# A convolution, attention and expert layer on one core: combine indices made a chunk ahead, gathers that wait for their quarter's sums, and a router product that waits for the counts' reading

## The chip, the core and the metric

The kernel runs on one core of one Trainium2 chip. Its engines are TensorE (PE in the profile; PEld is its weight load), VectorE (DVE), ScalarE (ACT), GpSimd (POOL) and SyncE (SP). Each runs its own list of instructions in order; they meet at semaphores only. The metric is the device time of one execution in microseconds (us), the median of several runs.

## The reference

The input x is 4 images of 256 channels and 64 x 64 points, all in fp32. Layer 0 is a deformable 3 x 3 convolution with normalization and a residual. Layer 1 works on 16384 tokens of 256 channels (4 images of 4096): shifted-window attention, then a mixture of experts. What the change touches is the latter:

```
logits = tokens @ router_w.T
probs = softmax(logits)
rw, re = top_k(probs, 2);  rw = rw / max(rw.sum(-1), 1e-12)
combine = zeros((N, 8)).at[arange(N)[:, None], re].set(rw)
out = tokens
for e in range(8):
    h = gelu(tokens @ w1[e] + b1[e])
    out = out + combine[:, e:e + 1] * (h @ w2[e] + b2[e])
```

So each token's output is the token itself plus two expert rows, each with its gate.

## The kernel before

A first stage (to about 1740 us) does the convolution. The change lies in the second, the token stage. It works in chunks of 512 tokens (four quarters of 128, index u; 32 chunks, 8 to an image) and in 50 steps. Step i does the attention of chunk i (i up to 31), routes chunk i - 1 (steps 1 to 32), runs nine expert tiles of chunk m = i - 9 (steps 9 to 40; slots 0 to 8 of the step, with the last outputs in step 41), and combines chunk c = i - 18 (steps 18 to 49). An image's first chunk is routed in another place of the step than the other chunks (steps 8, 16, 24, 32).

**Routing.** PE multiplies the turned tokens with the router's weights (L1915, into the PSUM bank pf, 128 to 159), as the last work of a step. In the next step DVE takes these logits, finds the two chosen experts of each token, and PE counts how many tokens before each one chose the same expert (`count_before`, L1793 to L1798, into pf 0 to 71). DVE's `places` reads the counts (L1385, L1386), works out each token's two rows in the experts' buffers, keeps them in row_hist and writes scat_idx (L1403), by which POOL scatters the tokens (L1143). The last of its operations raises the semaphore placed.

**Experts.** SP loads the tokens and weights of each tile (L1068, L1069), PE turns (pt), multiplies (ph), multiplies again (py), DVE adds the bias into one of four buffers ys (L1367), and SP stores these to results (L1075), eight tiles behind.

**Combine.** Four operations of DVE (L1623, L1627, L1631, L1633) turn row_hist into cidx, the rows of results in which a chunk's expert outputs lie. They stand at the start of the step, and raise cidx_ready. POOL waits for it and issues eight gathers (L1183), two for each quarter (k = 0, 1), into got. SP loads the chunk's tokens into acc (L1104), once the chunk before has been turned out. After slot 4 DVE adds: for all four quarters first k = 0 (L1658, waits for that quarter's two gathers), then k = 1 (L1662, raises acc_done). PE turns acc in two halves into pf (`turn_out`, L1698), ACT copies each half to final (L1304), and SP stores it.

The bank pf is shared by counts, logits and turned output. That is why the router's product waits for placed and, in steps that combine, for the copies of the turned output; and why `turn_out` waits for placed in a step in which an image begins.

## Time and profile before

| | |
|---|---|
| median of 3 runs | 3906.96 us (3903.76 to 3908.46) |
| the profiled execution's own time | 3905.79 us |
| its span, first to last instruction | 3903.6 us |
| PE, busy share of the span | 83% |
| DVE | 74% |
| POOL | 51% |
| ACT | 44% |

The busy shares are averages over stages with different limits. A timeline row gives the start, the duration, the engine, the line and the operation (out<-in, shapes, how many); what stands in square brackets is how long the engine sat idle before it, and what ended that. Matmul records can be missing here and there.

### The profile page before, as it was taken

The numbers are of one execution on the slowest core, as the hardware profiler recorded it, in microseconds if no ns is written. First come the engines' busy times: TensorE is split into PE (matmuls) and PEld (weight loads), VectorE is DVE, ScalarE is ACT, GpSimd is POOL, SyncE is SP. The second block draws the span as 40 slices with busy tenths as digits, with TensorE's granted clock in tenths as the row PEclk, the third lists the DMA queues.
The fourth block names the chain that finished last, engine by engine and source line by source line (L and its number), as shares of the span: only waits on it lengthen the run. The fifth ranks groups of instructions, "written<-read, shape, count | busy, mean of one in ns | idle before, by whom it ended". The sixth has DMA issues, their size and how long they took to land.

```text
span 3903.6 us, 70706 instructions
## 1 busy us (share of the span) xinstructions
PE 3257.7 (83%) x21394; PEld 2522.8 (65%) x21394; DVE 2898.1 (74%) x7338; ACT 1733.2 (44%) x3521; POOL 1988.5 (51%) x1974
## 2 busy tenths in 40 slices
PE   5899889998999888876777699998999899967741
PEld 2667667766777666654555577776777677756631
DVE  3988998999898999974777677766777687752222
ACT  2555555554555555542333244443445344433310
POOL 2666666666666766752333433334444544442234
PEclk9999999999999999997888799998999899989975
DMA  6999999999999999972111244435555555557754
GB/s 227 401 410 411 391 392 411 411 401 374 411 411 406 407 402 400 404 298 91 55 55 55 94 145 139 143 122 158 179 176 178 166 183 163 168 162 224 232 177 135
DMA packets 454653, 992.02 MB, mean 254 GB/s; under 512 B 76340, under 2 KB 253940, under 8 KB 453128
## 3 DMA queue, kind: packets, MB, share of 16 engines
q0 software_dynamic: 192000, 675.39, 44.7%
q1 hardware_dynamic: 262280, 312.11, 25.3%
q8 instruction: 179, 2.93, 0.3%
q14 instruction: 194, 1.59, 0.1%
HBM read 825.79 MB, written 161.52 MB: 253 GB/s over the span
## 4 chain that ended last, share of the span: by engine, by line
PE 21%; DVE 15%; issue 5%; ACT 4%; POOL 4%; SPq 3%; DMA 2%; ACTq 0%; DVEq 0%; POOLq 0%
PE ga L1777 3%; PE ph L1715 3%; PE fa L1767 3%; PE py L1724 3%; PE ga L1884 3%; PE pf L1915 2%; DVE ln_stats L1478 2%; POOL got L1183 2%; PE ga L1871 1%; DVE prob L1555 1%; DMA results<-ys 1%; DVE place L1387 1%; PE fa L1698 1%; DVE prob L1548 1%; DVE top L1547 1%
## 5 line engine op out<-in xcount | busy, mean ns | idle before, releaser
L351 POOL DMA_INDIRECT rows<-table,idx_all x1152 | 1100.9, 956 | 596.5 <-DVE mixed_sb L523 350.3
L684 PE MATMUL ps_conv<-sampled,weights 128*128 128x256 f32 x4608 | 1092.7, 380 | 0.0
L523 DVE SCALAR_TENSOR_TENSOR ps_acc<-rows,wts_all,ps_acc 128x256 f32<-128x256 f32 x2304 | 955.4, 481 | 137.3 <-ACT ps_acc L379 112.0
L684 PEld LDWEIGHTS ps_conv<-sampled,weights 128*128 128x128 f32 x4608 | 832.8, 191 | 89.7
L379 ACT ACTIVATE ps_acc<-rows,wts_all 128x256 f32<-128x256 f32 x1152 | 534.4, 476 | 620.4 <-DMA rows<-table,idx_all 440.1
L671 PE MATMUL ps_turn<-ident,mixed_sb 128*128 128x128 f32 x2304 | 370.3, 283 | 153.2 <-DVE mixed_sb L523 140.5
L523 DVE SCALAR_TENSOR_TENSOR mixed_sb<-rows,wts_all,ps_acc 128x256 f32<-128x256 f32 x1152 | 497.9, 473 | 0.0
L671 PEld LDWEIGHTS ps_turn<-ident,mixed_sb 128*128 128x128 f32 x2304 | 253.3, 141 | 345.6 <-DVE mixed_sb L523 298.3
L1155 POOL TENSOR_TENSOR ln_rs<-ln_var,c_power 128x4 f32<-128x4 f32 x64 | 65.8, 1028 | 692.2 <-DVE ln_var L1484 692.1
L1183 POOL DMA_INDIRECT got<-results,cidx x256 | 252.4, 986 | 294.2 <-DVE cidx L1633 223.0
L1724 PE MATMUL py<-w,hid_t 128*128 x1152 | 314.2, 396 | 95.5 <-DVE ys L1367 51.2
L386 ACT ACTIVATE sampled<-ps_turn 128x512 f32<-128x512 f32 x576 | 335.0, 582 | 121.3 <-PE ps_turn L671 120.7
L1143 POOL DMA_INDIRECT slots<-ctok,scat_idx x256 | 264.5, 1033 | 166.6 <-DVE scat_idx L1403 98.2
L1367 DVE TENSOR_TENSOR ys<-py,b 128x256 f32<-128x256 f32 x288 | 121.4, 422 | 304.6 <-PE py L1724 156.5
L1715 PE MATMUL ph<-xs_t,w 128*128 128x128 f32 x2304 | 318.5, 283 | 33.0 <-ACT hid_t L1233 33.0
L1715 PEld LDWEIGHTS ph<-xs_t,w 128*128 128x128 f32 x2304 | 291.1, 198 | 42.2 <-issue 42.1
L1724 PEld LDWEIGHTS py<-w,hid_t 128*128 128x128 f32 x1152 | 202.4, 196 | 126.6 <-issue 109.9
L1233 ACT ACTIVATE hid_t<-ph,b 128x128 f32<-128x128 f32 x576 | 180.3, 363 | 175.3 <-PE ph L1715 153.1
L1749 PE MATMUL fa<-nrm_t,wqk 128*128 128x512 f32 x512 | 235.5, 603 | 25.2 <-ACT qt L1250 14.2
L1225 ACT ACTIVATE xs_t<-pt 128x256 f32<-128x256 f32 x288 | 110.3, 383 | 181.1 <-PE pt L1698 180.4
L1749 PEld LDWEIGHTS fa<-nrm_t,wqk 128*128 128x128 f32 x512 | 96.6, 192 | 130.2 <-issue 93.8
L1777 PE MATMUL ga<-kdiag,qt 128*64 128x256 f32 x1024 | 170.5, 487 | 0.8 <-DVE prob L1548 0.8
(187 smaller groups left out, 4434.6 us busy)
## 6 DMA issues: line engine op xcount, KB each, us to landing
w<-in_w SPq DMA_DIRECT2D x288, 256.0 KB, 3.3
xs<-slots SPq DMA_DIRECT2D x288, 128.0 KB, 2.1
results<-ys SPq DMA_DIRECT2D x288, 128.0 KB, 3.1
table<-tok SPq DMA_DIRECT2D x68, 512.0 KB, 8.7
rows<-table,idx_all POOLq DMA_INDIRECT x1152, 11.6
raw<-in_x SPq DMA_DIRECT2D x8, 2048.0 KB, 11.1
conv_raw<-conv_sb SPq DMA_DIRECT2D x32, 512.0 KB, 7.8
firsts<-first SPq DMA_DIRECT2D x32, 512.0 KB
```

The lines of the kernel that those rows point to most:

```text
L351: pool.indirect_dma_start(rows[:, g % RING, :], None, tables[b], bass.IndirectOffsetOnAxis(idx_all[:, par, r, j, q, t:t + 1], 0))\
L379: act.activation(ps_acc[:, g % (2 * ACCS), :], rows[:, g % RING, 0:C], ACT.Copy, scale=wts_all[:, par, r, j, q, t, 0:1]).then_inc(scaled, 1)
L386: act.activation(sampled[:, pair % FILES, :, :].rearrange("p h n -> p (h n)"), ps_turn[:, pair % TURNS, :], ACT.Copy).then_inc(filed, 1)
L523: ins = dve.scalar_tensor_tensor(mixed_sb[:, g % (2 * MIX), :] if corner == CORNERS - 1 else ps_acc[:, g % (2 * ACCS), :], rows[:, g % RIN ...
L671: last = pe.matmul(ps_turn[:, pair % TURNS, at:at + P], mixed_sb[:, g % (2 * MIX), h * P:(h + 1) * P], ident[:, :], is_transpose=True, sta ...
L684: last = pe.matmul(ps_conv[:, s % 2, m, :], weights[:, t, h, m * P:(m + 1) * P], sampled[:, pair % FILES, h, :], start=(t == 0 and h == 0 ...
L1143: pool.indirect_dma_start(slots, bass.IndirectOffsetOnAxis(scat_idx[:, par, k, u:u + 1], 0), tok[:, par, u, :], None).then_inc(scattered[p ...
L1183: pool.indirect_dma_start(got[:, k, u, :], None, results[c // IMG_CHUNKS % KEPT], bass.IndirectOffsetOnAxis(cidx[:, par, k * SUBS + u:k * ...
L1715: last = pe.matmul(ph[:, f * P:(f + 1) * P], w1[:, r, h, f * P:(f + 1) * P], xs_t[:, (par + t + 1) % 2, h, :], start=(h == 0), stop=(h == ...
L1724: last = pe.matmul(py[:, 0:C], hid_t[:, (par + t) % 2, f, :], w2[:, f, e, :], start=(f == 0), stop=(f == HALVES - 1))
L1749: last = pe.matmul(fa[:, n, :], wqk[:, h, cols], nrm_t[:, h, :], start=(h == 0), stop=(h == HALVES - 1))
L1777: last = pe.matmul(ga[64 * side:64 * side + 64, u % 2, g * 256:g * 256 + 256], qt[:, g, cols], kdiag[:, g, :, cols], start=True, stop=True)
```

## The change

There are four edits. (1) The four operations that make cidx become a function, `combine_index(c)`, which DVE calls after slot 4, ahead of the sums, for chunk c + 1; for chunk 0 it is called there too. (2) POOL's gathers of a quarter also wait until acc_done says that this quarter of the chunk before is summed; before, this followed from the place of cidx behind the sums. (3) The sums go by quarter: k = 1 of quarter u - 1 behind k = 0 of quarter u. (4) A new semaphore, ranks_read, is raised by the operation that reads the counts last (L1386); the router's product, and `turn_out` where an image begins, wait for it and no longer for placed.

```diff
--- before.py
+++ after.py
@@ -931,6 +931,7 @@
         comb_ready = sem("comb_ready")
 
         ranked = sem("ranked")
+        ranks_read = sem("ranks_read")
         place_order = sem("place_order")
         placed = sem("placed")
         scattered = [sem(f"scattered{i}") for i in range(2)]
@@ -1179,9 +1180,10 @@
                         all_results(c // IMG_CHUNKS + 1)
                     pool.wait_ge(cidx_ready, c + 1)
                     for u in range(SUBS):
+                        at_least(pool, acc_done, (c - 1) * SUBS + u + 1)
                         for k in range(TOP_K):
                             pool.indirect_dma_start(got[:, k, u, :], None, results[c // IMG_CHUNKS % KEPT],
-                                                    bass.IndirectOffsetOnAxis(cidx[:, par, k * SUBS + u:k * SUBS + u + 1], 0))\
+                                                    bass.IndirectOffsetOnAxis(cidx[:, c % 2, k * SUBS + u:k * SUBS + u + 1], 0))\
                                 .then_inc(got_in[u], 16)
                 if att and has_front(i):
                     add_bo(i + 1, 1 - par)
@@ -1383,7 +1385,7 @@
                 dve.wait_ge(ranked, i + 1)
                 before_ = pf[:, 0:SUBS * E].rearrange("p (u e) -> p u e", e=E)
                 chained(dve.tensor_tensor(place[:, :, :], before_, over_u(filled[:, :]), ALU.add))
-                dve.tensor_tensor(filled[:, :], filled[:, :], pf[:, 64:64 + E], ALU.add)
+                dve.tensor_tensor(filled[:, :], filled[:, :], pf[:, 64:64 + E], ALU.add).then_inc(ranks_read, 1)
                 chained(dve.tensor_tensor(place[:, :, :], place[:, :, :], over_u(region[:, img % 2, :]), ALU.add))
                 chained(dve.tensor_tensor(place[:, :, :], place[:, :, :], sel[:, :, :], ALU.mult))
                 dve.tensor_reduce(high[:, :], place[:, :, :], AX_X, ALU.max)
@@ -1562,6 +1564,22 @@
                 backed(i, dve.tensor_tensor(flat, ga_all, flat, ALU.add))
                 norm_stats(1, i, res[:, par, :, :], backed)
 
+            def combine_index(c):
+                which, image = c, c // IMG_CHUNKS
+
+                mine = (P, TOP_K * SUBS, E)
+                ins = dve.tensor_tensor(region_of[:, :, :], row_hist[:, which, :].unsqueeze(2).broadcast_to(mine),
+                                        region[:, image % 2, :].unsqueeze(1).broadcast_to(mine), ALU.is_ge)
+                ins.then_inc(cidx_order, 1)
+                dve.wait_ge(cidx_order, 3 * c + 1)
+                dve.tensor_tensor(region_of[:, :, :], region_of[:, :, :],
+                                  shrink[:, image % KEPT, :].unsqueeze(1).broadcast_to(mine), ALU.mult)\
+                   .then_inc(cidx_order, 1)
+                dve.wait_ge(cidx_order, 3 * c + 2)
+                dve.tensor_reduce(shift_by[:, :], region_of[:, :, :], AX_X, ALU.add).then_inc(cidx_order, 1)
+                dve.wait_ge(cidx_order, 3 * c + 3)
+                dve.tensor_tensor(cidx[:, c % 2, :], row_hist[:, which, :], shift_by[:, :], ALU.subtract)\
+                   .then_inc(cidx_ready, 1)
             def routed_on(i, ins):
                 ins.then_inc(route_order, 1)
                 dve.wait_ge(route_order, rorder.next(i))
@@ -1616,22 +1634,6 @@
                     if exp:
                         expert_slot(m, t, m % 2, who)
 
-                if com:
-                    which, image = c, c // IMG_CHUNKS
-
-                    mine = (P, TOP_K * SUBS, E)
-                    ins = dve.tensor_tensor(region_of[:, :, :], row_hist[:, which, :].unsqueeze(2).broadcast_to(mine),
-                                            region[:, image % 2, :].unsqueeze(1).broadcast_to(mine), ALU.is_ge)
-                    ins.then_inc(cidx_order, 1)
-                    dve.wait_ge(cidx_order, 3 * c + 1)
-                    dve.tensor_tensor(region_of[:, :, :], region_of[:, :, :],
-                                      shrink[:, image % KEPT, :].unsqueeze(1).broadcast_to(mine), ALU.mult)\
-                       .then_inc(cidx_order, 1)
-                    dve.wait_ge(cidx_order, 3 * c + 2)
-                    dve.tensor_reduce(shift_by[:, :], region_of[:, :, :], AX_X, ALU.add).then_inc(cidx_order, 1)
-                    dve.wait_ge(cidx_order, 3 * c + 3)
-                    dve.tensor_tensor(cidx[:, par, :], row_hist[:, which, :], shift_by[:, :], ALU.subtract)\
-                       .then_inc(cidx_ready, 1)
                 if routes:
                     take_logits(i - 1)
                 if att:
@@ -1651,16 +1653,23 @@
                 if routes:
                     route(i - 1)
                 slot(4)
+                if com and c == 0:
+                    combine_index(0)
+                if com and c + 1 < STEPS:
+                    combine_index(c + 1)
                 if com:
                     dve.wait_ge(acc_in, (c + 1) * 16)
-                    for u in range(SUBS):
-                        dve.wait_ge(got_in[u], (c + 1) * 32)
-                        dve.scalar_tensor_tensor(acc[:, u, :], got[:, 0, u, :], gate_hist[:, c, u:u + 1], acc[:, u, :],
-                                                 ALU.mult, ALU.add).then_inc(acc_half, 1)
-                    for u in range(SUBS):
-                        dve.wait_ge(acc_half, c * SUBS + u + 1)
-                        dve.scalar_tensor_tensor(acc[:, u, :], got[:, 1, u, :], gate_hist[:, c, SUBS + u:SUBS + u + 1],
-                                                 acc[:, u, :], ALU.mult, ALU.add).then_inc(acc_done, 1)
+                    for u in range(SUBS + 1):
+                        if u < SUBS:
+                            dve.wait_ge(got_in[u], (c + 1) * 32)
+                            dve.scalar_tensor_tensor(acc[:, u, :], got[:, 0, u, :], gate_hist[:, c, u:u + 1],
+                                                     acc[:, u, :], ALU.mult, ALU.add).then_inc(acc_half, 1)
+                        if u > 0:
+                            v = u - 1
+                            dve.wait_ge(acc_half, c * SUBS + v + 1)
+                            dve.scalar_tensor_tensor(acc[:, v, :], got[:, 1, v, :],
+                                                     gate_hist[:, c, SUBS + v:SUBS + v + 1],
+                                                     acc[:, v, :], ALU.mult, ALU.add).then_inc(acc_done, 1)
                 if routes and new_image:
                     places(i - 1, 1 - par, (i - 1) // IMG_CHUNKS)
                 if front:
@@ -1830,7 +1839,7 @@
                     at_least(pe, out_kept, c * 2 + v)
                     if routes:
 
-                        pe.wait_ge(placed if new_image else route_in, i)
+                        pe.wait_ge(ranks_read if new_image else route_in, i)
                     for h in range(HALVES):
                         for u in (2 * v, 2 * v + 1):
                             at = h * 256 + (u % 2) * P
@@ -1909,7 +1918,7 @@
                     if com:
                         pe.wait_ge(out_kept, (c + 1) * 2)
                     if routes:
-                        pe.wait_ge(placed, i)
+                        pe.wait_ge(ranks_read, i)
                     for u in range(SUBS):
                         for h in range(HALVES):
                             last = pe.matmul(pf[:, 128 + u * E:128 + (u + 1) * E], tok_t[:, h, u * P:(u + 1) * P],
```

PE at the end of a step with experts: the second product of slot 8 (py), the router's product (pf), the scores of the next step (ga). Before:

```order
L996 TENSOR_LOAD words [waits y_kept,hid_kept]
L996 ISA x2
L1724 REGISTER_ALU
L1724 ISA
L1724 MATMUL py<-w2,hid_t 128x256
L1915 MATMUL pf<-wr,tok_t 128x8 [waits placed,n2_kept]
L1915 MATMUL pf<-wr,tok_t 128x8 x7
L1777 MATMUL ga<-kdiag,qt 64x256 [waits n2_kept,k_kept_dve,k_kept_act]
```

The same place now:

```order
L997 TENSOR_LOAD words [waits y_kept,hid_kept]
L997 ISA x2
L1733 REGISTER_ALU
L1733 ISA
L1733 MATMUL py<-w2,hid_t 128x256
L1924 MATMUL pf<-wr,tok_t 128x8 [waits ranks_read,n2_kept]
L1924 MATMUL pf<-wr,tok_t 128x8 x7
L1786 MATMUL ga<-kdiag,qt 64x256 [waits n2_kept,k_kept_dve,k_kept_act]
```

Nothing moved on PE; the product's wait names another semaphore. The other place is DVE in step 18, the first that combines, from the fourth expert slot (ys) over the sums (acc) to keep_v (vdiag). Before, the indices of chunk 0 stand 52 rows ahead of these rows:

```order
L1367 TENSOR_TENSOR ys<-py,b 128x256
L1658 SCALAR_TENSOR_TENSOR acc<-got,gate_hist,acc 128x256 [waits got_in0,acc_in]
L1658 SCALAR_TENSOR_TENSOR acc<-got,gate_hist,acc 128x256 [waits got_in1]
L1658 SCALAR_TENSOR_TENSOR acc<-got,gate_hist,acc 128x256 [waits got_in2]
L1658 SCALAR_TENSOR_TENSOR acc<-got,gate_hist,acc 128x256 [waits got_in3]
L1662 SCALAR_TENSOR_TENSOR acc<-got,gate_hist,acc 128x256 [waits acc_half] x4
L1515 TENSOR_TENSOR vdiag<-fa,bv 64x16x32 [waits v_ready]
```

Now:

```order
L1581 TENSOR_TENSOR cidx<-row_hist,shift_by 128x8 [waits cidx_order]
L1571 TENSOR_TENSOR region_of<-row_hist,region 128x64
L1575 TENSOR_TENSOR region_of<-region_of,shrink 128x64 [waits cidx_order]
L1579 TENSOR_REDUCE shift_by<-region_of 128x8 [waits cidx_order]
L1581 TENSOR_TENSOR cidx<-row_hist,shift_by 128x8 [waits cidx_order]
L1665 SCALAR_TENSOR_TENSOR acc<-got,gate_hist,acc 128x256 [waits got_in0,acc_in]
L1665 SCALAR_TENSOR_TENSOR acc<-got,gate_hist,acc 128x256 [waits got_in1]
L1670 SCALAR_TENSOR_TENSOR acc<-got,gate_hist,acc 128x256 [waits acc_half]
L1665 SCALAR_TENSOR_TENSOR acc<-got,gate_hist,acc 128x256 [waits got_in2]
L1670 SCALAR_TENSOR_TENSOR acc<-got,gate_hist,acc 128x256 [waits acc_half]
L1665 SCALAR_TENSOR_TENSOR acc<-got,gate_hist,acc 128x256 [waits got_in3]
L1670 SCALAR_TENSOR_TENSOR acc<-got,gate_hist,acc 128x256 [waits acc_half] x2
```

The first row is the end of chunk 0's indices, the next four are chunk 1's; in later steps there is one such set, and before the first sum there. The second operation of a quarter now follows the first of the next. On POOL the eight gathers, which waited once for cidx_ready, now come in four pairs:

```order
L1185 DMA got<-results0,cidx 128x256 [waits acc_done,cidx_ready]
L1185 DMA got<-results0,cidx 128x256
L1185 DMA got<-results0,cidx 128x256 [waits acc_done]
L1185 DMA got<-results0,cidx 128x256
L1185 DMA got<-results0,cidx 128x256 [waits acc_done]
L1185 DMA got<-results0,cidx 128x256
L1185 DMA got<-results0,cidx 128x256 [waits acc_done]
L1185 DMA got<-results0,cidx 128x256
```

Their place among POOL's other work (between the sum with x and the sum with the output's bias) is the same.

## Rows read from the trace of the kernel before

**Rows 1.** The page: the chain that ended last, its shares by engine.

```profile
PE 21%; DVE 15%; issue 5%; ACT 4%; POOL 4%; SPq 3%; DMA 2%; ACTq 0%; DVEq 0%; POOLq 0%
```

**Rows 2.** Who waited for whom on PE: us in total, times, longest.

```profile
PE pf L1698 <- DVE acc L1662: 115.9, 17, 14.9
...
PE pf L1915 <- DVE scat_idx L1403: 43.1, 25, 2.6
PE ph L1715 <- ACT hid_t L1233: 33.0, 34, 1.5
```

**Rows 3.** Timeline of PE, the router's product in steps 0 and 3.

```profile
1840.36 3.59 PE L1915 MATMUL pf<-wr,tok_t 128*128 128x8 f32 x16 [1.11 <-ACT tok_t L1345]
...
1978.38 3.55 PE L1915 MATMUL pf<-wr,tok_t 128*128 128x8 f32 x16 [2.59 <-DVE scat_idx L1403]
```

**Rows 4.** Timeline of PE and ACT at the end of step 21.

```profile
2922.04 2.07 PE L1915 MATMUL pf<-wr,tok_t 128*128 128x8 f32 x16 [1.50 <-DVE scat_idx L1403]
2924.04 3.45 PE L1777 MATMUL ga<-kdiag,qt 128*64 128x256 f32 x16
...
2918.60 1.02 ACT L1345 ACTIVATE tok_t<-ga 128x1024 f32<-128x1024 f32 x1 [2.35 <-PE ga L1698]
```

**Rows 5.** Timeline of DVE in the same place.

```profile
2917.88 0.16 DVE L1386 TENSOR_TENSOR filled<-filled,pf 128x8 f32<-128x8 f32 x1
...
2921.73 0.16 DVE L1403 TENSOR_SCALAR scat_idx<-both 128x4 int32<-128x4 f32 x1
```

**Rows 6.** Windows (start:end, us, busy PE, PEld, DVE, ACT, POOL, granted clock, DMA); PE timelines of two other steps.

```profile
2924.00:2927.40 3.40, 3.40 (x17) 1.91 (x17) 1.42 (x6) 0.00 (x0) 2.49 (x4) 0.55 0.47 169
...
2433.60 2.00 PE L1777 MATMUL ga<-kdiag,qt 128*64 128x256 f32 x16
...
2271.61 1.91 PE L1698 MATMUL ga<-ident,ctok 128*128 128x128 f32 x8 [0.15 <-DVE ctok L1489]
```

**Rows 7.** Timeline of DVE in step 18.

```profile
2712.32 0.22 DVE L1623 TENSOR_TENSOR region_of<-row_hist,region 128x64 f32<-128x64 f32 x1
...
2713.09 0.17 DVE L1633 TENSOR_TENSOR cidx<-row_hist,shift_by 128x8 int32<-128x8 f32 x1
...
2746.28 1.67 DVE L1662 SCALAR_TENSOR_TENSOR acc<-got,gate_hist,acc 128x256 f32<-128x256 f32 x4
...
2752.40 1.23 DVE L1562 TENSOR_TENSOR res<-ga,res 128x1024 f32<-128x1024 f32 x1 [1.49 <-PE ga L1884]
```

**Rows 8.** Timeline of POOL in the steps that only combine.

```profile
3780.04 0.95 POOL L1183 DMA_INDIRECT got<-results,cidx  x1 [5.70 <-DVE cidx L1633]
...
3794.70 0.95 POOL L1183 DMA_INDIRECT got<-results,cidx  x1 [4.94 <-DVE cidx L1633]
...
3803.45 0.95 POOL L1183 DMA_INDIRECT got<-results,cidx  x1 [0.30 <-issue]
...
3883.58 0.95 POOL L1183 DMA_INDIRECT got<-results,cidx  x1 [4.94 <-DVE cidx L1633]
```

**Rows 9.** Timelines of DVE and PE in the second of these rounds.

```profile
3801.45 0.48 DVE L1658 SCALAR_TENSOR_TENSOR acc<-got,gate_hist,acc 128x256 f32<-128x256 f32 x1 [7.02 <-DMA got<-results,cidx]
...
3806.19 0.48 DVE L1658 SCALAR_TENSOR_TENSOR acc<-got,gate_hist,acc 128x256 f32<-128x256 f32 x1 [2.01 <-DMA got<-results,cidx]
3806.59 1.66 DVE L1662 SCALAR_TENSOR_TENSOR acc<-got,gate_hist,acc 128x256 f32<-128x256 f32 x4
...
3809.41 1.09 PE L1698 MATMUL pf<-ident,acc 128*128 128x128 f32 x4 [0.78 <-ACT final L1304]
```

**Rows 10.** DMA issues, 3780 to 3895 us: count, KB each, median us to landing.

```profile
acc<-firsts SPq DMA_DIRECT2D x8, 512.0 KB, 4.3
```

**Rows 11.** Timeline of SP's queue behind the last expert tiles.

```profile
3763.90 0.43 SPq L1104 DMA_DIRECT2D acc<-firsts  x1
```

**Rows 12.** The chain in time, steps 35 and 36: landings of two result stores.

```profile
3603.46 3.40 DMA results<-ys
...
3615.59 5.42 DMA results<-ys
```

## The prediction

> **What bounds the kernel now.** I read the page's chain first, then who waits for whom on PE, then single stretches of the timeline. The chain [rows 1] has PE at 21% and DVE at 15% as the largest shares: no engine is full throughout, so each stage has to be read by the wait that ends last in it. The change touches the token stage alone (from about 1740 us; the convolution before it is the same text). On PE two waits there belong to lines of the change [rows 2]: 43.1 us before the router's product (L1915), which waited for DVE to write the scatter indices, in 25 steps; and 115.9 us before the output turn (L1698), which waited for the combine sums.
>
> The stage has 50 steps of three kinds. Steps 1 to 7 have no experts. There the router's product comes 2.59 us late [rows 3]; in step 0, where it waits for no placing, it waited 1.11 us for ACT's copy of the turned tokens instead. In steps 9 to 31 the expert tiles fill PE and the wait is mostly 1.50 us [rows 4]. ACT's copy in that step was done at 2918.60 + 1.02 = 2919.62, before PE was free (2922.04 - 1.50 = 2920.54), so nothing but DVE's scatter indices held PE. The reading of the counts, L1386, ended at 2917.88 + 0.16 = 2918.04; the last scatter index, L1403, at 2921.89 [rows 5]. In steps 41 to 49 only the combine is left and each chunk is one serial loop [rows 8, 9]: eight gathers on POOL, landing, sums, then the next indices. From 3780.04 to 3883.58 it went round seven times, 14.79 us each.
>
> **Part 1, the router's product waits for the counts' reading.** No instruction is added; an increment moves from L1403 to L1386, 3.85 us earlier. In steps 1 to 7 the next bound is ACT's copy, as in step 0: 2.59 - 1.11 = 1.48 us, seven times, 10.4 us. In the other 18 recorded waits (43.1 - 7 x 2.59 = 25.0 us) PE and ACT are ready, so I count all of it. What follows starts from the product: the scores on PE, DVE's shift of them (which has waited for PE), and by way of these the exponentials. DVE itself does not become late: it is through its 1.5 us of normalizing and waits for the scores. Together 35.4 us. The wait cannot come later than before, so there is no loss here; if a third of it turns up at PE's next wait for hid_t [rows 2], it is 24.
>
> **The clock.** Behind the wait and the sixteen tiny router matmuls the granted clock fell: 0.55 of full speed over 2924.00 to 2927.40 [rows 6], which is mostly the 1.2 GHz level, and the first scores took 3.45 us there [rows 4] against 2.00 for the same sixteen in a step where the clock stayed at 2.4 GHz [rows 6]. So up to 1.45 us in each of 18 steps, 26 us, could come back, and nothing must: in step 9, which shows no wait before L1915, the low clock fell on the token transposes ahead of it, 1.91 us for eight matmuls [rows 6]. I take 10, nearer to nothing, because the tiny matmuls of the router and of the counting stay. The Trainium skill ("TensorE: Matmul & The Clock Gate", HAM oscillation) says that idle gaps between bursts of matmuls put the array back to half rate, so that taking gaps away keeps it at full rate. By that rule alone it would be the whole 26 and not 10; step 9 speaks against all of it, and it is the fourth rival.
>
> **Part 2, the last nine chunks.** Indices are there a chunk ahead, and a quarter's two gathers wait only for that quarter's sums of the chunk before. POOL then issues 8 x 1.25 us (8.75 from the first to the last gather, 3794.70 to 3803.45, and one more 1.25) = 10.0 us per chunk. The other loop runs through the accumulators, which are loaded only when the chunk before is turned out: 8.75, landing 2.74 (3803.45 to 3806.19), the last quarter's three operations 0.48 + 0.41 + 0.41 = 1.30 [rows 9], turn 0.13 + 1.09, load 4.3 [rows 10], three operations to the first finished quarter 1.30, release 0.26: 19.9 us over two chunks, 9.9 each. With the slowest load that adds about half a us a chunk. Both loops and their friction: I take 10.2. Upper bound 11.8: the first quarter's sum came 5.5 us after its last gather (3795.95 by the 1.25 steps, 3801.45), when accumulators and output were under way, not 2.74; 2.8 more in the two-chunk loop and in the first quarter. The lower bound is POOL's 10.0. Seven rounds: 7 x (14.79 - 10.2) = 32.1 (21 to 33.5).
>
> Ahead of them, the gathers of the first combine-only chunk no longer wait for DVE to drain the experts. Its accumulator load stays where it is, at 3763.90 [rows 11], lands at 3768.2, the first quarter is summed 1.30 later, POOL starts the next gathers 0.26 after: 3769.8 instead of 3780.04, 10.2 us. At the end the second half is turned 1.30 + 0.13 after the last landing instead of 3.22 (3806.19 to 3809.41 [rows 9]): 1.8. Part 2 gives 44.1 us, bounds 32 to 46.
>
> **Part 3, what it costs.** In step 18 the first chunk's indices now stand behind the fourth expert slot, just ahead of the sums that need their gathers; before, they were at the step's start [rows 7] and the gathers were hidden. POOL waits for them with its gathers, and DVE waits for the gathers with everything behind: keep_v, the fifth slot, the second normalization; PE waits for keep_v before it turns x. Working: DVE is there at 2744.70, indices 0.94 (2712.32 to 2713.26), release 0.26, eight gathers 8.75, landing 2.74, three operations 1.30: 2758.7, where the sums had ended at 2746.28 + 1.67 = 2747.95. Of the 10.8 us, 1.49 lie in DVE's wait before L1562 [rows 7]; 9.3 remain, and PE comes out of it idle, so I take 10 (9 to 13), once.
>
> In steps 19 to 31 the four index operations (0.94) move from the step's start to its middle, where the same 1.49 of waiting covers them; without that cover they would cost 13 x 0.94 = 12. Step 24 has the tile table there and pays 0.9. In steps 32 to 40 the first half's sums are ready 0.94 - 0.41 later for the output turn, nine times, at most 4.8; SP's queue and the landing of the results bound half of these steps, so 2. Step 32 wins 0.8, since its placing follows the sums and the last quarter needs three operations instead of five behind its landing. All this: -2 (-8 to +1).
>
> **Sum.** 35.4 + 10 + 44.1 - 10 - 2 = 77.5 us. The profiled execution took 3905.8 us (span 3903.6); the median of the runs is 1.2 above it. 3907.0 - 77.5 = 3829.5, so 3830.
>
> **Rivals.**
> 1. The forecast: 3830, its own range 3813 to 3848, chance 0.52.
> 2. The router's gain is taken back by PE's next waits, hid_t above all (33.0 us, 34 times [rows 2]), or by a low clock that falls elsewhere. For it: the waits are short and close together. Against: the chain to hid_t starts at the scores, which come earlier too. Then part 1 and the clock together give about 10: 3907 - 10 - 44 + 12 = 3865, range 3850 to 3880. Chance 0.18.
> 3. Part 2 does not overlap as it says: the quarter's gathers wait in fact for the accumulators' load, and with output and gathers on the same queues the round is 11.8 to 13: 11 to 20 us less, 3841 to 3850. For it: the 5.5 us landing. Against: the last quarter, which closes the loop, is issued 4.8 us behind the load. Chance 0.15. The Trainium skill ("DMA: Bandwidth & Descriptors", Issuing engines are not separate DMA queues) says that transfers of all issuing engines share the same sixteen DMA engines and interleave; the 5.5 against 2.74 agrees. By that rule alone the gathers of every round would be slow and the upper bound, 11.8, would hold.
> 4. The clock comes back wholly: 16 us more, 3814. Chance 0.08.
> 5. Slower. In steps 32 to 40 a chunk's gathers now run right behind the sums, in the middle of the step, beside the experts' result stores instead of at its start. Such a store landed in 3.40 us alone and in 5.42 under other traffic [rows 12], and the ring of result buffers puts stores on the chain. If all 81 stores there took 2.02 more, that is 164 us; it decides from 38 stores on (77.5 / 2.02); with all that are not slow already (about 50) 101, so 3931. Against it: the gathers move the same bytes as before and three or four stores a step already met them. Chance 0.04.
> The remaining 0.03 is no change, several small losses at once.
>
> About 0.2% (8 us) is what a measurement of this kernel can tell from no change. Faster 0.93, within it 0.03, slower 0.04. The range of 8 in 10: the forecast's own and most of cases 2, 3 and 4, 3808 to 3868.
>
> **What would show it.** Router: no wait before its product on DVE in steps 9 to 31, and about 1.1 us on ACT in steps 1 to 7; if step length there stays at 51.7 us, part 1 is wrong. Clock: the first scores at 2.0 us in about a third of the steps that had 3.4. Combine-only rounds: POOL's gathers without a gap at 10.0 to 10.5 us a chunk; gaps before the first quarter mean the accumulators' loop. Step 18: one DVE wait of some 11 us for the gathers and a long PE wait before x is turned; if it is absent, I have misread the order. Steps 32 to 40: as long as before within 0.5 us each; a us or more longer would mean rival 5.

## The result and the profile after

The changed kernel takes 3881.66 us (median of 7 runs, 3869.56 to 3890.27) against 3906.96: ratio 0.9925, 95% interval 0.9912 to 0.9937. It is faster by 25 us, where 77 were predicted, and lies outside the range of 3808 to 3868. Its profiled execution took 3873.93 us, 31.9 less than that of before and 7.7 under the median; the places below are in this one.

The lengths of the stages, taken from the PE timeline (start of the router's product in one step to its start in a later one; "rest" is from step 31's product to the end of the span), with the experiments told of further down. The last column is the busy time of DVE's 64 softmax divisions.

| kernel | median, us | steps 1-8 | 9-17 | 18 | 19-31 | rest | divisions |
|---|---|---|---|---|---|---|---|
| before | 3906.96 | 383.1 | 487.4 | 53.6 | 694.3 | 444.9 | 86.0 |
| after | 3881.66 | 386.4 | 482.2 | 65.8 | 690.8 | 401.8 | 127.0 |
| e1 router only | 3890.30 | 386.4 | 482.2 | 50.9 | 681.5 | 442.2 | 119.8 |
| e2 combine only | 3877.96 | 383.2 | 487.4 | 66.3 | 695.2 | 400.9 | 84.4 |
| e3 after, add early | 3821.35 | 372.7 | 471.6 | 62.8 | 666.5 | 406.5 | 78.7 |
| e4 after, first indices early | 3857.71 | 383.8 | 481.4 | 50.9 | 692.8 | 401.5 | 125.9 |
| e5 before, add early | 3908.81 | 382.5 | 487.7 | 51.7 | 696.4 | 442.0 | 80.5 |
| e6 router and add early | 3845.13 | 371.3 | 472.8 | 49.7 | 665.2 | 440.5 | 78.5 |
| e7 = e3 and e4 | 3811.68 | 372.2 | 476.8 | 48.8 | 667.0 | 406.4 | 78.4 |
| e8 = e7, two accumulators | 3802.76 | 373.1 | 471.6 | 49.8 | 666.8 | 395.4 | 78.4 |
| e9 after, short add | 3799.72 | 372.6 | 466.3 | 62.2 | 653.4 | 404.9 | 81.1 |
| e10 = e8, light tail | 3799.34 | 372.7 | 471.7 | 49.8 | 665.9 | 393.7 | 78.7 |
| e11 = e8, add second | 3815.52 | 372.3 | 480.3 | 48.4 | 679.0 | 390.4 | 78.8 |
| e12 = e8, add third | 3781.98 | 372.1 | 473.2 | 48.6 | 654.6 | 390.3 | 78.4 |

From before to after: 4.2 us are lost ahead of step 0's product (the same text; this start lies between 1838.9 and 1846.9 in the runs here), 3.3 in steps 1 to 8, 12.2 in step 18; 5.2 are won in steps 9 to 17, 3.5 in 19 to 31, and 43.1 in the rest. Sum, unrounded, -32.0. The rest brought in sum what was expected of it. The attention steps, where 45 us were expected, brought 5.4 beside step 18.

The page of the profile after, the chain by engine and DVE's and PE's busy time; and who waited for whom on PE (us in total, times, longest), to be held against [rows 1, 2]:

```profile
PE 3260.6 (84%) x21394; PEld 2535.3 (65%) x21394; DVE 2936.8 (76%) x7338; ACT 1734.7 (45%) x3521; POOL 1985.8 (51%) x1974
...
PE 23%; DVE 13%; issue 5%; ACT 4%; POOL 4%; SPq 3%; DMA 2%; ACTq 0%; DVEq 0%; POOLq 0%
```

```profile
PE pf L1707 <- DVE acc L1670: 87.4, 22, 9.2
...
PE ph L1724 <- ACT hid_t L1235: 38.2, 34, 1.5
...
PE ga L1707 <- DVE prob L1550: 22.3, 13, 4.3
...
PE ga L1707 <- DVE prob L1557: 20.0, 9, 2.9
...
PE fa L1707 <- DVE vdiag L1517: 13.2, 2, 10.4
```

The router's wait for the scatter indices, 43.1 us in [rows 2], is gone; what is left are waits for ACT's copy in steps 0 to 8, 10.0 us (2.2 before). PE's timeline after, at the ends of steps 3 and 21, shows that the first link did what was forecast:

```profile
1982.41 3.58 PE L1924 MATMUL pf<-wr,tok_t 128*128 128x8 f32 x16 [1.11 <-ACT tok_t L1347]
...
2939.89 1.85 PE L1924 MATMUL pf<-wr,tok_t 128*128 128x8 f32 x16
2941.66 2.00 PE L1786 MATMUL ga<-kdiag,qt 128*64 128x256 f32 x16
```

In step 3 it waits 1.11 us for ACT's copy instead of 2.59 [rows 3]; in step 21 it does not wait and the first scores take 2.00 us instead of 3.45 [rows 4]. Behind the products of steps 9 to 30 the first scores took more than 3 us in 18 of 22 cases before, in 2 of 22 after. And yet a step is hardly shorter. DVE's busy time is up by 38.7 us (2898.1 before) with the same 7338 instructions. One group has it all, the softmax division, in which DVE multiplies the exponentials by the inverse of their sum (groups by line and form, busy and mean ns of one; before, then after):

```profile
L1555 DVE TENSOR_TENSOR prob<-prob,inverse 128x1024 f32<-128x1024 f32 x64 | 86.0, 1344 | 2.2
```

```profile
L1557 DVE TENSOR_TENSOR prob<-prob,inverse 128x1024 f32<-128x1024 f32 x64 | 127.0, 1984 | 2.2
```

What follows the product of step 21, that is step 22, on DVE and POOL, before and then after (below, also PE):

```profile
2935.13 1.23 DVE L1555 TENSOR_TENSOR prob<-prob,inverse 128x1024 f32<-128x1024 f32 x1
...
2931.88 0.96 POOL L1143 DMA_INDIRECT slots<-ctok,scat_idx  x1 [0.30 <-issue]
2932.85 2.38 POOL L1136 TENSOR_TENSOR xl<-xl,yl 128x1024 f32<-128x1024 f32 x1
```

```profile
2951.43 3.89 DVE L1557 TENSOR_TENSOR prob<-prob,inverse 128x1024 f32<-128x1024 f32 x1
...
2950.88 0.96 POOL L1144 DMA_INDIRECT slots<-ctok,scat_idx  x1 [0.30 <-issue]
2951.87 2.36 POOL L1137 TENSOR_TENSOR xl<-xl,yl 128x1024 f32<-128x1024 f32 x1
...
2955.24 1.27 DVE L1547 SCALAR_TENSOR_TENSOR prob<-ga,bias 128x512 f32<-128x512 f32 x2
...
2957.80 1.23 DVE L1550 TENSOR_TENSOR prob<-prob,top 128x1024 f32<-128x1024 f32 x1
...
2959.08 1.09 PE L1707 MATMUL ga<-ident,prob 128*128 128x128 f32 x8 [1.50 <-DVE prob L1550]
```

POOL adds the convolution's output to the input tokens of chunk i+2 (xl) behind the eight scatters, which start at the scatter indices, and these did not move: in step 3 the last of them starts 0.31 us ahead of the router's product before and 1.17 behind it after, and these 1.48 us are just what the product gained. Before, the division of step 22 began 0.10 us before that add ended. Now DVE is there earlier, meets the add from its beginning, and ends 1.09 us after it (2955.32 against 2954.23). Of the 62 divisions of steps 1 to 31, 25 overlap the add after, and each ends 1.09 to 1.13 us behind its end, however early it began; the other 37 took at most 1.26. Before, 14 overlapped and ended 1.09 to 1.21 behind it, but four of them lost 1.25 us by that, four 0.44 and six nothing. The router's gain is turned into waiting inside a DVE instruction, which no wait view shows. The second half of the scores (L1547 to L1550) stands behind that division on DVE, so PE sees it further down as a wait for the softmax (22.3 us on L1550 and 20.0 on L1557; the same lines of before, L1548 and L1555, had 4.9 and 12.8).

### The profile page after: what moved, and what is told of

Same layout as the page of the kernel before. It is cut to its first block, busy times and chain, and to the rows that moved or that the text cites. A ratio compares the mean times of both kernels' runs of the same rounds, so it can differ in the third digit from the quotient of the medians.

```text
span 3871.6 us, 70737 instructions
## 1 busy us (share of the span) xinstructions
PE 3260.6 (84%) x21394; PEld 2535.3 (65%) x21394; DVE 2936.8 (76%) x7338; ACT 1734.7 (45%) x3521; POOL 1985.8 (51%) x1974
## 4 chain that ended last, share of the span: by engine, by line
PE 23%; DVE 13%; issue 5%; ACT 4%; POOL 4%; SPq 3%; DMA 2%; ACTq 0%; DVEq 0%; POOLq 0%
PE ph L1724 4%; PE py L1733 3%; PE fa L1776 3%; PE ga L1893 2%; DVE prob L1557 2%; PE ga L1786 2%; PE ga L1707 2%; PE pf L1924 2%; PE ga L1880 2%; DVE ln_stats L1480 1%; POOL got L1185 1%; POOL slots L1144 1%; DVE prob L1550 1%; DVE top L1549 1%; DVE total L1555 1%
## 5 line engine op out<-in xcount | busy, mean ns | idle before, releaser
L1156 POOL TENSOR_TENSOR ln_rs<-ln_var,c_power 128x4 f32<-128x4 f32 x64 | 65.8, 1028 | 684.1 <-DVE ln_var L1486 684.1
L1733 PE MATMUL py<-w,hid_t 128*128 x1152 | 322.2, 404 | 83.9 <-DVE ys L1369 64.7
L1724 PE MATMUL ph<-xs_t,w 128*128 128x128 f32 x2304 | 329.0, 289 | 38.2 <-ACT hid_t L1235 38.2
L1144 POOL DMA_INDIRECT slots<-ctok,scat_idx x256 | 260.1, 1016 | 165.7 <-DVE scat_idx L1405 97.3
L1724 PEld LDWEIGHTS ph<-xs_t,w 128*128 128x128 f32 x2304 | 301.0, 204 | 47.9 <-issue 47.6
L650 PE MATMUL ps_off<-padded,woff 128*32 128x512 f32 x1152 | 148.6, 610 | 5.9 <-DVE padded L463 5.9
## 6 DMA issues: line engine op xcount, KB each, us to landing
rows<-table,idx_all POOLq DMA_INDIRECT x1152, 11.8
```

What stands on the lines that cost most here:

```text
L1144: pool.indirect_dma_start(slots, bass.IndirectOffsetOnAxis(scat_idx[:, par, k, u:u + 1], 0), tok[:, par, u, :], None).then_inc(scattered[p ...
L1724: last = pe.matmul(ph[:, f * P:(f + 1) * P], w1[:, r, h, f * P:(f + 1) * P], xs_t[:, (par + t + 1) % 2, h, :], start=(h == 0), stop=(h == ...
L1733: last = pe.matmul(py[:, 0:C], hid_t[:, (par + t) % 2, f, :], w2[:, f, e, :], start=(f == 0), stop=(f == HALVES - 1))
```

## The experiments

All ratios stand against the kernel before in runs on the same chip; its median lay between 3907.0 and 3909.3 us, so a difference of two other kernels is uncertain by some 2 us. One theory goes through all runs: **port** (the name is explained in the last section), that DVE's division cannot run beside POOL's add and the add's place takes the router's gain back. Its rivals are named with each run.

**e1**, the router's wait alone: of the change this kernel has only the new increment on the reading of the counts and PE's two waits for it.

> The kernel before with the router's wait alone changed (edit 4); the combine is that of before. Port theory: the router starts 1.5 us earlier but the eight scatters on POOL still start at the scatter indices, and POOL's add of the next tokens behind them holds the same time; DVE's division of the softmax now meets that add and waits for its end. Steps 1 to 31 keep their length within 0.5 us, and the kernel is 0 to 10 us faster: 3897 to 3907. Rival, combine theory: the router's gain is there (35 to 45 us, so 3862 to 3872) and it is the combine's new order in DVE's middle of the step that takes it back in the changed kernel.

Measured 3890.3 (ratio 0.9960, 0.9946 to 0.9973), 17 less than before. Neither number was met, but the table speaks for the port theory: with the old combine the router brings 17 and not 45, and steps 1 to 17 are those of the changed kernel to 0.1 us. The divisions rise by 34 us without any of the combine's edits:

```profile
L1556 DVE TENSOR_TENSOR prob<-prob,inverse 128x1024 f32<-128x1024 f32 x64 | 119.8, 1872 | 2.2
```

**e2**, the combine alone: the changed kernel with PE's two waits on `placed`.

> The changed kernel, but the router's product waits for the scatter indices again, so only the combine part is new. Port theory: nearly all of the gain of the changed kernel is here: 43 from the tail and the last steps less 12 for step 18, so about 31 less than before: 3870 to 3882, equal to the changed kernel within 10 us. Combine theory: the attention steps lose some 35 to 40 us by the combine, so 3905 to 3915.

Measured 3877.96 (0.9921, 0.9908 to 0.9935): the combine theory is out as it stood. By itself the combine, with its four index operations in DVE's middle, costs steps 19 to 31 0.9 us in all (695.2 against 694.3). The changed kernel's gain is the combine's; with it, the router's new wait adds nothing. One thing is left of that theory: with the router's wait changed in both, steps 19 to 31 are 9.3 us longer with the new combine (690.8) than with the old (e1, 681.5), and their divisions take 58.1 us against 51.1. With the add moved the difference is 1.3 (e3 666.5, e6 665.2). So the combine's new order costs something, but nearly all of it by the same meeting.

**e3**, the changed kernel with the add moved:

```diff
-                if att and has_input(i):
-                    add_x(i + 2, par)
+                if i == 0:
+                    add_x(2, par)
 ...
                         inverse_root(0, i + 2)
+                    if has_input(i + 1):
+                        add_x(i + 3, 1 - par)
                     if not new_image:
                         scatter(i - 1, 1 - par)
```

> The changed kernel with POOL's add of the tokens of chunk i+2 ahead of the eight scatters instead of behind them. Port theory: the add then runs beside DVE operations that have one input in PSUM or only one input, the division takes 1.23 us everywhere instead of up to 3.9, and the router's gain comes out: 25 to 40 us less than the changed kernel, 3842 to 3857. Rival, clock theory: what the router gains goes into low clock elsewhere whatever POOL does: the same as the changed kernel within 8 us, 3874 to 3890.

Measured 3821.35 (0.9777, 0.9763 to 0.9790), 60 less than the changed kernel, more than expected. No division overlaps the add any more. The clock theory is out: with the add moved, no low clock elsewhere takes the gain back. The add now runs beside DVE's four normalizing operations, and these pay something (mean 812 ns, 452 in the changed kernel):

```profile
L1493 DVE TENSOR_SCALAR nrm<-xt,ln_mv,ln_rs 128x256 f32<-128x256 f32 x128 | 96.1, 812 | 9.1 <-POOL ln_rs L1156 9.1
L1559 DVE TENSOR_TENSOR prob<-prob,inverse 128x1024 f32<-128x1024 f32 x64 | 78.7, 1230 | 2.2
```

**e4**, the changed kernel with `combine_index(0)` moved from behind the fourth slot to the start of step 18.

> The changed kernel with the first chunk's combine indices made at the start of step 18 (where they stood before) and all others a chunk ahead. If the exposed gathers of step 18 are the whole of that step's 12 us, 10 to 12 us less than the changed kernel: 3868 to 3874. Rival: DVE's place in the step decides, and the stall moves to the next wait: same as the changed kernel, 3876 to 3888.

Measured 3857.71 (0.9874, 0.9859 to 0.9889), 24 less than the changed kernel, twice what was expected. Step 18 itself gives 14.9 (65.8 to 50.9). The other 9 of the medians are not settled: in the two profiled executions 2.5 lie ahead of step 0 and 2.6 in steps 1 to 8, where nothing differs, and the changed kernel's own runs spread over 21 us.

**e5** and **e6**, the kernel before with the add moved as in e3, without and with the router's wait.

> The kernel before, with nothing of the change, and POOL's add of the next tokens ahead of the eight scatters. Port theory: in the trace before, the division already lost 7 us in all to that add (83.6 us busy in 62 divisions, against 76.3 where it is ahead of the scatters), so 0 to 10 less than before: 3897 to 3907. Rival, that the moved add alone is the gain (shorter POOL chain to the gathers, whatever the router does): 40 us or more less than before: 3867 or lower.

> The kernel before with the router's wait changed (edit 4) and POOL's add ahead of the scatters; the combine is that of before. Port theory: router and clock bring what was predicted for them, 45 us, and the 7 of the add: 3850 to 3862. Rival, that the two do not add up: the router brings 17 as it does without the moved add: about 3885.

Measured 3908.81 (1.0002, 0.9992 to 1.0011) and 3845.13 (0.9842, 0.9826 to 0.9859). Alone, the router brings 17 and the add 0; together 64. The expected ranges are missed by 2 us (e5, longer) and 5 us (e6, shorter). Each of the two waits, PE's for the indices and DVE's inside the division, holds the same chain, and only when both are gone does it move freely. Steps 1 to 31 of e6 are 59.4 us shorter than before. The predicted 35.4 for the wait and up to 26 for the clock make 61.4; no run measures the two apart.

**e9**, the changed kernel with the add in its place but short: `xl[:, par, :, 0:64]` and the same columns of the others; the rest of the sum is left out.

> The changed kernel with POOL's add of the next tokens at its place behind the scatters, but over 64 of 512 columns (the rest of the sum is left out, so the tokens are not the reference's); order, waits, scatters and gathers stay. Port theory: the division waits for what is left of the add, so it takes 1.2 to 1.6 us instead of up to 3.9, and the time is that of the early add within 10 us: 3812 to 3832. Rival, that the place of the add in POOL's queue (when the gathers start, what stands behind the scatters) made the difference: the division stays long or the gain stays away, 3860 to 3885.

Measured 3799.72 (0.9719, 0.9703 to 0.9736). Nothing is moved in any queue, and the gain is there: it is how long the add runs beside DVE that costs. An earlier start of the gathers, which stand behind the add on POOL, is not the reason: steps 1 to 17 have no gathers and are shorter than in e3 (838.9 us against 844.3). It went further than e3 since this add also spares the normalizing operations (steps 19 to 31: 653.4 against 666.5):

```profile
L1557 DVE TENSOR_TENSOR prob<-prob,inverse 128x1024 f32<-128x1024 f32 x64 | 81.1, 1268 | 2.2
...
L1137 POOL TENSOR_TENSOR xl<-xl,yl 128x128 f32<-128x128 f32 x32 | 27.0, 843 | 18.4 <-ACT yl L1218 17.8
```

**e7** and **e8**: e3 and e4 together; and on top two accumulators, `acc[:, c % 2]`, each loaded a chunk ahead with a semaphore of its own.

> The changed kernel with the add ahead of the scatters and the first chunk's indices at the start of step 18. Step 18 took 62.8 us with the add alone and 50.9 with the indices alone, so 12 less than the 3821 of the add alone: 3806 to 3813. Rival, that the stall of step 18 hides another wait there: 3818 to 3824.

> The kernel of the run before (add early, first indices early) with two accumulators, each loaded a chunk ahead. If the accumulators' load bounds the combine-only rounds, these go from 11.3 us to POOL's 10.0 to 10.3: 7 to 9 us less in seven rounds, and up to 5 at the first of them, where the load waits behind the result stores: 7 to 14 less than the run before. Rival, landing theory: the quarter's gathers land late by the traffic of gathers and output, and the round stays at 11.1 us or more: less than 3 us gained.

Measured 3811.68 (0.9745, 0.9729 to 0.9762) and 3802.76 (0.9724, 0.9708 to 0.9740). e7 is as expected. e8 gains 9, but not where the load theory said: a round of the tail (from a chunk's first gather to the next chunk's, mean of the last 7) goes from 11.11 to 10.91 us, and 9.2 us lie ahead of the first of them. The wait for the load is gone and one for the gathers' landing stands there. POOL and DVE of e8 in the tail:

```profile
3737.14 0.95 POOL L1188 DMA_INDIRECT got<-results,cidx  x1 [0.88 <-DVE acc L1675]
...
3747.79 0.95 POOL L1188 DMA_INDIRECT got<-results,cidx  x1 [0.87 <-DVE acc L1675]
...
3746.16 0.49 DVE L1670 SCALAR_TENSOR_TENSOR acc<-got,gate_hist,acc 128x256 f32<-128x256 f32 x1 [4.45 <-DMA got<-results,cidx]
```

**e10**, e8 with short stores and loads in its last nine chunks: `cols = SUBS * C if exp else 64` for the accumulator, 32 columns for each of the two output stores; the rest of these chunks' output is left out.

> The kernel with two accumulators (e8), whose last nine chunks store only 64 of 512 output columns and load 64 of 1024 accumulator values per partition (the rest of these chunks' output is left out); gathers, sums and waits are the same. If the transfers of output and accumulators beside the gathers hold the landing of a chunk's first quarters, the rounds go from 10.9 to POOL's 10.0 to 10.2 us and the kernel is 5 to 9 us faster than e8's 3803: 3794 to 3798. Rival: the landing is late by the gathers' own traffic or by DVE's index operations ahead of the sums: rounds stay at 10.7 us or more, 3800 to 3804.

Measured 3799.34 (0.9716, 0.9700 to 0.9732): 3.4 less than e8. The rounds went to 10.23 us and POOL no longer waits ahead of a chunk; 4.8 us in seven rounds, of which the start of the tail took some back (304.2 us behind step 31's product against 300.5), so that the kernel gained less than expected. So output and accumulators beside the gathers hold the quarter's landing; which of the two does it more is not shown. POOL of e10, first gathers of two chunks:

```profile
3738.48 0.95 POOL L1190 DMA_INDIRECT got<-results,cidx  x1 [0.30 <-issue]
...
3748.63 0.95 POOL L1190 DMA_INDIRECT got<-results,cidx  x1 [0.30 <-issue]
```

**e11** and **e12**, e8 with the add between the scatters, behind the first and behind the second:

```diff
                             tok[:, par, u, :], None).then_inc(scattered[par], 16)
+                        if u == 0 and k == 1:      # e11: k == 0
+                            behind_second()        # the add_x of e3
```

> The kernel with two accumulators (e8), with POOL's add behind the first of the eight scatters instead of ahead of all eight. Ahead of them it runs beside DVE's four normalizing operations (nrm), which took 3.44 us there instead of 1.53, and the steps 19 to 31 took 50.0 us against 48.6 with the short add. Port theory: behind the first scatter it runs beside operations that read PSUM or a single tensor to reduce; nrm goes back to 1.5 us, the division stays at 1.23, steps 19 to 31 go to 48.6 to 49.2, and the kernel takes 3803 less 10 to 20: 3783 to 3793. Rival: the add meets the softmax's subtraction or the division again: 3800 or more.

> The kernel with two accumulators (e8), with POOL's add behind the second of the eight scatters. Behind the first, the third normalizing operation of DVE (from 3225.56) waited until 0.17 us after the end of POOL's add (3228.73), although the add's own record begins only at 3226.38: the add holds DVE back from some 0.8 us before its recorded start. One scatter later (1.26 us) the hold begins behind the four operations' end. Port theory: nrm at 1.5 us, division at 1.23, softmax's subtraction at most 0.5 longer; steps 19 to 31 at 48.7 to 49.3 us, and 3803 less 13 to 20: 3783 to 3790. Rival: nrm or the subtraction is held as long as before, 3800 or more.

e11 measured 3815.52 (0.9768, 0.9752 to 0.9785), 13 worse than e8: a miss, by the normalizing operations, which its rival did not name either. e12 measured 3781.98 (0.9673, 0.9657 to 0.9689), 1 us under the expected range, and is the fastest kernel here, 126 us under before and 100 under the changed one. DVE and POOL in e11, then in e12:

```profile
3224.92 0.73 DVE L1501 TENSOR_SCALAR nrm<-xt,ln_mv,ln_rs 128x256 f32<-128x256 f32 x2
...
3225.56 3.34 DVE L1501 TENSOR_SCALAR nrm<-xt,ln_mv,ln_rs 128x256 f32<-128x256 f32 x1
...
3225.30 1.05 POOL L1147 DMA_INDIRECT slots<-ctok,scat_idx  x1 [1.36 <-DVE scat_idx L1415]
3226.38 2.35 POOL L1140 TENSOR_TENSOR xl<-xl,yl 128x1024 f32<-128x1024 f32 x1
```

```profile
3203.64 1.53 DVE L1501 TENSOR_SCALAR nrm<-xt,ln_mv,ln_rs 128x256 f32<-128x256 f32 x4
...
3208.30 1.55 DVE L1560 TENSOR_TENSOR prob<-prob,top 128x1024 f32<-128x1024 f32 x1
...
3206.38 2.38 POOL L1140 TENSOR_TENSOR xl<-xl,yl 128x1024 f32<-128x1024 f32 x1
```

In e11 the third normalizing operation is caught and PE waits 2 us for it; in e12 all four are through in 1.53, and the softmax's subtraction loses 0.3.

## Why the prediction was wrong, step by step

- **Part 1, the router.** The wait went as forecast, on both bounds (ACT's copy with 1.11 us, no wait from step 9). The step that failed is the sentence behind it: the scores, DVE's shift and "by way of these the exponentials" come earlier, and "DVE itself does not become late". The chain was followed to the exponentials and not to the division behind them, where POOL's add stood, pinned to the scatter indices that the change leaves in place. "There is no loss here" was wrong by the same step: steps 1 to 8 lost 3.3, with 7.6 us more in their divisions; with the add moved they won 11.8 (e6). In all, the divisions took 41.0 us more, and steps 1 to 17 and 19 to 31 brought 5.4 us where 45 were forecast for all. The sign was to be seen before: a mean of 1344 ns for the division, while the first of step 22 took 1.23 us.
- **The clock**, 10. The first scores came back in nearly all steps, not in a third, so the term seems too small; in the changed kernel it was lost with the rest. Together, with the add out of the way, both terms came to 59.4 (e6) where 45.4 were forecast.
- **The second rival** came nearest: 3865, range 3850 to 3880, against a median of 3881.7 and 3873.9 in the profile. That the gain comes back as PE's next waits is right in kind. But the wait for hid_t rose by 5.2 us alone, the waits for the softmax by 24.6 (L1550 and L1557), and what makes them, POOL's add, stands in no rival; with the add moved the clock took nothing back. That its time is near is mostly luck.
- **Part 2, the rounds**, 32.1 at 10.2 us each. Measured 11.23 us, 24.9 in all (first gathers at 3774.67 and 3853.30, seven rounds); this term was too large by 7.2, inside its own bound of 11.8. The third rival, 11.8 to 13, is right in kind: the round waits for the accumulators (38.9 us, 8 times, in DVE's waits), and with these loaded ahead it waits for the landing. In e10, with short stores and loads beside the gathers, the round is 10.23, near the forecast.

```profile
3800.43 0.34 SPq L1105 DMA_DIRECT2D acc<-firsts  x1
...
3804.84 0.48 DVE L1665 SCALAR_TENSOR_TENSOR acc<-got,gate_hist,acc 128x256 f32<-128x256 f32 x1 [5.04 <-DMA acc<-firsts]
...
3808.49 0.94 POOL L1185 DMA_INDIRECT got<-results,cidx  x1 [1.10 <-DVE acc L1670]
```

- **Part 2, start and end.** From step 31's product to the first gather of the tail 16.4 us were won (321.3 to 304.9), with 9 forecast (10.2 and 0.8 less 2); at the end 1.7, with 1.8. The sum of the rest, 43.1 against 42.9, is near only because two errors cancel, which is luck. The last stretch, from the first sum of step 40 to that gather, went from 34.0 to 24.2 us, much as forecast. The surplus is in steps 32 to 40, where a small loss was forecast: from one step's first sum to the next it is 29.46 us against 30.27 (mean of six), and DVE's waits for the ring of result buffers fell from 111.0 us to 80.4 between 3440 and 3760. The gathers' new place does not explain that: in e1, e5 and e6, which have the combine of before, the same interval is 29.67, 29.59 and 29.85, and the waits are 86.0, 79.0 and 97.3. What does it stays open; 2.7 to 4.4 us of the rest come without the combine (442.2, 442.0 and 440.5 against 444.9). It is against the fifth rival in any case.
- **Part 3, step 18**, 10 (9 to 13): 12.2 against before; against e4, which differs in the place of these indices alone, 14.9, outside the bounds. The stall is there as described, in three waits for gathers (4.46, 2.44 and 0.82 us). A further part of some 3 us is again a meeting with POOL, here its four additions of the output bias: a sum that takes 0.48 us elsewhere took 3.52 and ended 0.29 behind them (DVE, POOL and PE of after):

```profile
2753.70 0.48 DVE L1665 SCALAR_TENSOR_TENSOR acc<-got,gate_hist,acc 128x256 f32<-128x256 f32 x1 [4.46 <-DMA got<-results,cidx]
2756.61 0.48 DVE L1665 SCALAR_TENSOR_TENSOR acc<-got,gate_hist,acc 128x256 f32<-128x256 f32 x1 [2.44 <-DMA got<-results,cidx]
...
2758.72 3.52 DVE L1670 SCALAR_TENSOR_TENSOR acc<-got,gate_hist,acc 128x256 f32<-128x256 f32 x1
...
2759.19 2.75 POOL L1161 TENSOR_TENSOR res<-xt,bo 128x256 f32<-128x256 f32 x4
...
2766.08 1.94 PE L1707 MATMUL fa<-ident,xl 128*128 128x128 f32 x8 [10.42 <-DVE vdiag L1517]
```

- **Part 3, the index operations in the middle**: covered, as forecast, as far as e2 shows it (0.9 us, with the combine's other edits); beside the router's new wait see there.

## What to carry to other kernels

When a wait goes, follow the engine that it frees past its next wait, to everything that it now runs beside: a delay can be what keeps two engines off a resource that they share. Look for it in the groups of instructions: a form whose mean lies well above its shortest, as 1344 ns against 1.23 us here, may be waiting inside the instruction, and no view of waits shows that. Then move the less urgent of the two, and try the place on the chip: one scatter, 1.3 us, lies between e11 and e12, and 33.5 us of the kernel's time.

## What the runs showed of the hardware that was not expected

- A DVE operation with two inputs in SBUF (the engines' on-chip memory) waits for the whole of a POOL addition: 3.89 us instead of 1.23 beside one of 2.36. So does DVE's normalizing tensor-scalar operation (3.34 us in e11, where two others took 0.73 together). The Trainium skill ("SBUF — State Buffer", Who interferes with whom) says that a DVE instruction with two SBUF inputs contends with a POOL instruction that reads SBUF for a port that the two engines share, and that the one that issues second is blocked until the first is done. The 25 overlaps agree with the blocking. It is also said there that whichever issues first has the port; by the recorded starts, 12 of the 25 divisions began 0.1 to 0.4 us ahead of the add and waited nevertheless.
- The add seems to hold DVE before its record begins, by up to 0.8 us, or its record begins late; the rows cannot tell which. In e11 the operation of 3225.56 waited until the add was done, and the add's row starts at 3226.38, behind a scatter that runs until 3226.35. The scatter itself is not what holds: in e12 one of 3204.02 runs beside three of the same operations, and all four take 1.53 us. In e12 the add's row starts 1.2 us behind the end of the normalizing operations, and they are not held.
- POOL's indirect transfers do not hold DVE (in the kernel before, the softmax's subtractions and divisions beside them alone took 1.22 to 1.23 us), but are held by it: of the 32 that took over 1.25 us in steps 1 to 31 before, 31 lie beside such a subtraction or division and end 0.82 to 0.87 us behind its end. They take up to 1.99 us instead of 0.96.
